# Attention in groups of four units, with denominators in four column tiles and reciprocals spread by DMA

### What does this kernel compute?

```python
q = (jnp.einsum('btk,ok->bto', x, Wq) / scale).reshape(b, t, H, hd)   # scale = 1024 ** 0.25
kk = (jnp.einsum('btk,ok->bto', x, Wk) / scale).reshape(b, t, H, hd)
v = jnp.einsum('btk,ok->bto', x, Wv).reshape(b, t, H, hd)
att = jax.nn.softmax(jnp.einsum('bthd,bshd->bhts', q, kk), axis=-1)
a = jnp.einsum('bhts,bshd->bthd', att, v).reshape(b, t, k)
x = _layernorm(x + jnp.einsum('btk,ok->bto', a, Wu) + bu)
...
x_scale = jnp.maximum(jnp.max(jnp.abs(x), axis=-1, keepdims=True), 1e-6) / 127.0
x_q = jnp.clip(jnp.round(x / x_scale), -128, 127).astype(jnp.int8)
f = (x_q @ weight_q.T) * x_scale * weight_scale + bias
out = _layernorm(x + f)
```

### What does the change do?

Attention now goes by groups of four units: the values of four units in one visit, and their denominators in another. A denominator matmul has 32 columns of ones instead of 64, and four of them (two units, two heads each) go to four 32-column positions of the array; `den_ps` so holds, for each head, two partial sums, each 32 times over. VectorE copies `den_ps` to SBUF, two DMAs lay one row of each tile out over 64 partitions by 8, VectorE adds the partial sums and takes the reciprocal, one DMA writes it to a DRAM tensor, and two more spread it over the 64 rows of each head. ScalarE has no part in it any more. Exponential tiles go from five to seven, staging tiles from three to two, but the first 24 loads may also use eight slices of the still unused `k_sb`, so that ten are in flight. The filler starts at slot 73 of 257 and then goes on without gaps, the transposes are cut into two slots, and the early loads of the second sequence are spread out, each with its cast two groups later.

```diff
-NE = 5
-NST = 3
+NE = 7
+NST = 2
+N_WIDE = 24
+BUFFER = [i % (NST + 8) if i < N_WIDE else i % NST for i in range(len(LOADS))]
...
-F_SLOTS = [("tr", 0, 8), ("f0", 0, 2), ("f0", 2, 5), ("f0", 5, 8),
+F_SLOTS = [("tr", 0, 4), ("tr", 4, 8), ("f0", 0, 4), ("f0", 4, 8),
            ("f1", 0, 2), ("f1", 2, 4), ("f1", 4, 6), ("f1", 6, 8)]
...
+    out = [[] for _ in range(73)]
+    for tg in range(1, 4):
+        c0 = 16 * seq + 4 * (tg - 1)
+        for kind, c in chunk_blocks(c0, c0 + 3, c0 - 1 if tg > 1 else None, False):
+            out += [[(c, *part, 0)] for part in (U_SLOTS if kind == "U" else F_SLOTS)]
...
+    for q in range(128):
+        n = n0 + 4 * q
+        yield ("scores", n)
+        yield from fill.slot(slots[2 * q], 2)
+        if q % 4 == 2 and q >= 4:
+            yield ("recip", n // 16 - 1)
+        yield ("scores", n + 1)
+        if q > 0:
+            yield ("values", n - 4)
+        yield ("scores", n + 2)
+        if q > 0:
+            yield ("dens", n - 4)
+            if q % 4 == 0:
+                yield ("dens_out", n // 16 - 1)
+        yield ("scores", n + 3)
+        yield from fill.slot(slots[2 * q + 1], 2)
+        if q % 4 == 3 and q >= 4:
+            yield ("normalise", n // 16 - 1)
...
@@ the DMA queue (SyncE) @@
+                elif what == "dens_out":
+                    m = at[0]
+                    s.wait_ge(den_dve, m + 1)
+                    if m >= 1:
+                        s.wait_ge(recip_dve, m)
+                    s.dma_start(out=den_cols[:, 0:8], in_=den_rows[0:64:32, :]
+                                ).then_inc(den_cols_in, 16)
+                    s.dma_start(out=den_cols[:, 8:16], in_=den_rows[64:128:32, :]
+                                ).then_inc(den_cols_in, 16)
+                elif what == "recip":
+                    m = at[0]
+                    s.wait_ge(recip_dve, m + 1)
+                    if m >= 1:
+                        s.wait_ge(rden_in, 32 * m)
+                        s.wait_ge(norm_dve, m)
+                    s.dma_start(out=rec_dram.rearrange("h (k j) -> (h k) j", j=8),
+                                in_=rec_cols[:]).then_inc(rec_out, 16)
+                    s.wait_ge(rec_out, 16 * (m + 1))
+                    for h in range(2):
+                        s.dma_start(out=rden[64 * h:64 * h + 64, :],
+                                    in_=rec_dram[h:h + 1, :].to_broadcast([64, 512])
+                                    ).then_inc(rden_in, 16)
...
@@ TensorE @@
+            def dens(n):
+                for i in (n, n + 2):
+                    first, last = i % 16 == 0, i % 16 == 14
+                    for k in range(4):
+                        mm = te.matmul(den_ps[32 * k:32 * k + 32, :], ones[:],
+                                       exp_tile(i + k // 2)[:, 512 * (k % 2):512 * (k % 2) + 512],
+                                       start=first, stop=last, tile_position=(0, 32 * k),
+                                       skip_group_check=True)
+                mm.then_inc(dens_pe, 1)
...
@@ ScalarE @@
-                    sc.activation(out=lnd[:], in_=den_ps[:], func=AF.Ln).then_inc(ln_act, 1)
...
-                    sc.activation(out=rden[:], in_=lnd[:], func=AF.Exp, scale=-1.0
-                                  ).then_inc(recip_act, 1)
...
@@ VectorE @@
+                v.tensor_copy(out=den_rows[:], in_=den_ps[:]).then_inc(den_dve, 1)
...
+                v.tensor_tensor(out=den_cols[:, 0:8], in0=den_cols[:, 0:8],
+                                in1=den_cols[:, 8:16], op=ALU.add).then_inc(sum_dve, 1)
...
+                v.reciprocal(out=rec_cols[:], in_=den_cols[:, 0:8]).then_inc(recip_dve, 1)
```

More of the change, by code:

```diff
@@ L46 @@
 CAST = {what: i + 1 for i, what in enumerate(LOADS)}
+N_WIDE = 24
+BUFFER = [i % (NST + 8) if i < N_WIDE else i % NST for i in range(len(LOADS))]
+BEFORE = [max((j for j in range(i) if BUFFER[j] == b), default=None)
+          for i, b in enumerate(BUFFER)]
+USE = [BUFFER[:i].count(b) for i, b in enumerate(BUFFER)]
 def v_groups(seq):
@@ L80, in __init__ @@
     def __init__(self):
-        self.norms = [[], []]
+        self.norms = [[], [], []]
         self.ends = [[], [], []]
@@ L90, in slot @@
             if hi == 8 and piece == "u1":
-                self.norms[1].append(c)
+                self.norms[lag].append(c)
                 if c + 1 < 32:
@@ L104, with attention_slots @@
            ("u1", 0, 2), ("u1", 2, 4), ("u1", 4, 6), ("u1", 6, 8)]
-F_SLOTS = [("tr", 0, 8), ("f0", 0, 2), ("f0", 2, 5), ("f0", 5, 8),
+F_SLOTS = [("tr", 0, 4), ("tr", 4, 8), ("f0", 0, 4), ("f0", 4, 8),
            ("f1", 0, 2), ("f1", 2, 4), ("f1", 4, 6), ("f1", 6, 8)]
-def slots_of(blocks):
-    out = [[(c, *part, 0)] for kind, c in blocks for part in (U_SLOTS if kind == "U" else F_SLOTS)]
-    return [[]] * (64 - len(out)) + out
+def attention_slots(seq):
+    out = [[] for _ in range(73)]
[3 more added lines that the diff above has]
+            out += [[(c, *part, 0)] for part in (U_SLOTS if kind == "U" else F_SLOTS)]
+    return out
 def whole_pieces(blocks):
@@ L121, in whole_pieces, with load @@
             yield from ((c, "tr"), (c, "f0"), (c, "f1"))
+def load(u):
+    yield ("load", u)
+    yield ("cast", u)
 def projections(seq, fill):
@@ L127, in projections @@
         for u in range(N_SEQ0):
-            yield ("load", u)
+            yield from load(u)
         yield ("xres", 0)
@@ L142, in projections @@
             for t in range(4):
-                yield ("load", CAST["wk", 1, t] - 1)
+                yield from load(CAST["wk", 1, t] - 1)
         if g == 31:
             for t in range(4, 8):
-                yield ("load", CAST["wk", 1, t] - 1)
+                yield from load(CAST["wk", 1, t] - 1)
         if 32 <= g < 64 and g % 4 == 3:
-            yield ("load", CAST["wq", 1, (g - 32) // 4] - 1)
+            yield from load(CAST["wq", 1, (g - 32) // 4] - 1)
         if pieces and (g % 4 == 3 or g % 4 == 1 and pieces[0][1] == "tr"):
@@ L157, in attention @@
     n0 = 512 * seq
[L158 to L177, removed]
+    slots = attention_slots(seq)
+    early = []
+    if seq == 0:
+        first = CAST["x", 1, 0, 0] - 1
+        early = ([(4 + 3 * i, first + i) for i in range(8)] +
+                 [(68 + 6 * i, first + 8 + i) for i in range(4)] +
+                 [(100 + 6 * i, first + 12 + i) for i in range(4)])
+    for q in range(128):
[16 more added lines that the diff above has]
+            yield ("normalise", n // 16 - 1)
+        for at, u in early:
+            if q == at:
+                yield ("load", u)
+            if q == at + 2:
+                yield ("cast", u)
+    yield from fill.slot(slots[256], 2)
     yield ("values", n0 + 508)
-    yield ("values", n0 + 510)
+    yield ("dens", n0 + 508)
+    yield ("dens_out", n0 // 16 + 31)
     yield ("recip", n0 // 16 + 31)
@@ L235, in build_program @@
     ident = nc.dram_tensor("ident", [128, 128], BF16, kind="ExternalInput").ap()
+    rec_dram = nc.dram_tensor("rec_dram", [2, 512], F32, kind="Internal").ap()
     out = nc.dram_tensor("out", [NSEQ, T, D], F32, kind="ExternalOutput").ap()
@@ L248, in build_program @@
         stage = [sb(f"stage{i}", 1024, F32) for i in range(NST)]
-        exp4 = sb("exp4", 1024, BF16)
-        lnd = sb("lnd", 512, F32)
+        exp_more = sb("exp_more", 3072, BF16)
+        den_rows = sb("den_rows", 512, F32)
+        den_cols = sb("den_cols", 16, F32)
+        rec_cols = sb("rec_cols", 8, F32)
         rden = sb("rden", 512, F32)
@@ L260, in build_program @@
         ident_sb = sb("ident_sb", 128, BF16)
-        ones = sb("ones", 64, BF16)
+        ones = sb("ones", 32, BF16)
         nhalf = sb("nhalf", 1, F32)
@@ L280, in build_program @@
         setup_pool = S("setup_pool")
-        stage_in = [S(f"stage_in{i}") for i in range(NST)]
+        stage_in = [S(f"stage_in{i}") for i in range(NST + 8)]
         cast_pool = S("cast_pool")
@@ L287, in build_program @@
         exp_act = S("exp_act")
-        values_pe = S("values_pe")
-        ln_act = S("ln_act")
-        recip_act = S("recip_act")
+        dens_pe = S("dens_pe")
+        den_dve = S("den_dve")
+        den_cols_in = S("den_cols_in")
+        sum_dve = S("sum_dve")
+        recip_dve = S("recip_dve")
+        rec_out = S("rec_out")
+        rden_in = S("rden_in")
         norm_dve = S("norm_dve")
@@ L306, in exp_tile @@
             i = n % NE
-            return exp4.ap() if i == 4 else wring[:, 4096 + 1024 * i:4096 + 1024 * i + 1024]
+            if i < 4:
+                return wring[:, 4096 + 1024 * i:4096 + 1024 * i + 1024]
+            return exp_more[:, 1024 * (i - 4):1024 * (i - 4) + 1024]
         def proj_bank(g):
@@ L328, in staged @@
         def staged(u):
-            s = stage[u % NST]
+            b = BUFFER[u]
+            if b >= NST:
+                return k_sb.ap().bitcast(F32)[:, 1024 * (b - NST):1024 * (b - NST) + 1024]
+            s = stage[b]
             return s.ap().bitcast(I8)[:, 0:1024] if LOADS[u][0] == "w8" else s[:]
```

(51 more changed lines are left out.)

### What does the profiler show before the change?

The page is one execution under the profiler, slowest core; times in us unless marked ns, Lnnn a source line. Parts: engine busy times, 40 slices in busy tenths (PEclk is TensorE's granted clock), DMA queues, the critical chain, the costliest instruction groups (busy, mean ns, idle before and its releaser), DMA issues.

```text
span 1629.9 us, 26805 instructions; the slowest of 8 cores (1625.4 to 1629.9 us)
## 1 busy us (share of the span) xinstructions
PE 1479.7 (91%) x8960; PEld 533.4 (33%) x8960; DVE 521.6 (32%) x768; ACT 1103.1 (68%) x1249; POOL 301.3 (18%) x294
## 2 busy tenths in 40 slices
PE   5999988898999999999999998889999999999843
PEld 1444422222333333333444432223333333333311
DVE  0112100003434343444455410001433433343565
ACT  0111299997999999998111129999999999999500
POOL 3323100004111221312332200000211221021141
PEclk8999999999999999999999999999999999999977
DMA  8544100003011110201532000000000100100110
GB/s 247 166 130 129 27 1 1 1 1 130 27 40 66 40 40 27 78 27 65 156 104 94 37 14 1 1 1 14 27 27 27 40 27 27 40 27 27 40 52 39
DMA packets 23746, 84.07 MB, mean 52 GB/s; under 512 B 2752, under 2 KB 3776, under 8 KB 23616
## 3 DMA queue, kind: packets, MB, share of 16 engines
q1 hardware_dynamic: 23616, 82.36, 15.4%
HBM read 65.57 MB, written 16.78 MB: 51 GB/s over the span
## 4 chain that ended last, share of the span: by engine, by line
PE 73%; ACT 10%; issue 6%; DVE 4%; DMA 4%; POOL 1%; ACTq 0%; SPq 0%; DVEq 0%; POOLq 0%
PE sc_ps L491 16%; PE sc_ps L476 14%; PE op_ps L510 13%; PE den_ps L520 10%; ACT wring L595 7%; PE p_ps L561 7%; PE p_ps L554 6%; PE sc_ps L436 6%; DMA stage<-x_f 2%; ACT exp L595 2%; ACT rden L608 2%; DMA stage<-wv 1%; PE sc_ps L561 1%; DVE z L692 1%; PE p_ps L557 1%
## 5 line engine op out<-in xcount | busy, mean ns | idle before, releaser
L595 ACT ACTIVATE wring<-sc_ps 128x1024 bf16<-128x1024 f32 x820 | 806.0, 1027 | 74.8 <-PE sc_ps L493 73.5
L491 PE MATMUL sc_ps<-unit,k_sb 64*128 64x512 bf16 x1024 | 394.0, 386 | 60.7 <-ACT wring L595 39.6
L493 PE MATMUL sc_ps<-unit,k_sb 64*128 64x512 bf16 x1024 | 396.9, 388 | 0.0
L512 PE MATMUL op_ps<-wring,v_sb 128*64 128x512 bf16 x820 | 272.0, 393 | 0.0
L510 PE MATMUL op_ps<-wring,v_sb 128*64 128x512 bf16 x820 | 271.9, 393 | 0.0
L520 PE MATMUL den_ps<-wring,ones 128*64 128x512 bf16 x820 | 262.1, 381 | 0.0
L522 PE MATMUL den_ps<-wring,ones 128*64 128x512 bf16 x820 | 262.0, 381 | 0.0
L491 PEld LDWEIGHTS sc_ps<-unit,k_sb 64*128 64x128 bf16 x1024 | 94.6, 93 | 462.1 <-issue 459.8
L476 PE MATMUL sc_ps<-unit,wring 128*128 128x512 bf16 x1024 | 223.5, 379 | 0.0
L595 ACT ACTIVATE exp<-sc_ps 128x1024 bf16<-128x1024 f32 x204 | 209.4, 1027 | 15.3 <-PE sc_ps L493 14.7
L436 PE MATMUL sc_ps<-wring,unit 128*128 128x512 bf16 x512 | 121.8, 399 | 23.3 <-POOL wring L390 18.7
(11 more groups left out here) (66 smaller groups left out, 1549.6 us busy)
## 6 DMA issues: line engine op xcount, KB each, us to landing
stage<-x_f SPq DMA_DIRECT2D x32, 512.0 KB, 5.8
xb<-x_tm SPq DMA_DIRECT2D x32, 512.0 KB, 3.3
out<-z SPq DMA_DIRECT2D x32, 512.0 KB, 2.6
stage<-wv SPq DMA_DIRECT2D x16, 512.0 KB, 5.2
stage<-wk SPq DMA_DIRECT2D x16, 512.0 KB, 5.7
stage<-wq SPq DMA_DIRECT2D x16, 512.0 KB, 5.6
stage<-wu SPq DMA_DIRECT2D x8, 512.0 KB, 4.8
stage<-w SPq DMA_DIRECT2D x8, 128.0 KB, 2.4
```

Of the source, the lines that this page charges most:

```text
L491: te.matmul(sc_ps[n % 2][:, 0:512], k_sb[0:64, ko:ko + 128], q[0:64, 512 * j:512 * j + 512], start=True, stop=True)
L493: te.matmul(sc_ps[n % 2][:, 512:1024], k_sb[64:128, ko:ko + 128], q[64:128, 512 * j:512 * j + 512], start=True, stop=True).then_inc(scores ...
L512: te.matmul(op[64:128, :], v_sb[:, vo + 64:vo + 128], ex[:, 512:1024], start=first, stop=last, tile_position=(0, 64), skip_group_check=True)
L595: sc.activation(out=exp_tile(n), in_=sc_ps[n % 2][:], func=AF.Exp).then_inc(exp_act, 1)
```

### What were the times without the change?

| what | before |
|---|---|
| time, median of 3 runs | 1634.01 us (1631.39 to 1691.87) |
| profiled execution: time, span of the slowest core | 1631.49 us, 1629.9 us |
| busy: PE, ACT, DVE, POOL | 1479.7, 1103.1, 521.6, 301.3 us |
| mean granted TensorE clock by core | 0.974 to 0.979 |
| 0 to 70 us: PE busy, DMA share | 46.73 us, 0.73 |
| 570 to 690 us (with filler): PE, ACT busy | 118.32, 110.59 us |
| chain that ended last: PE, ACT | 73%, 10% |

### Faster or slower?

Change in run time: -1.5%.

The kernel takes 1606.97 us (median of 4 runs, 1605.08 to 1607.99) against 1632.7 us before; the ratio is 0.9849, 95% interval 0.9825 to 0.9872. That is 26 us less, where 94 were forecast. One run of before in the chip's slower state, 1691.87 us, is in the median and not in the ratio, by which the gain is 25 us.

The account below looks back on a forecast made before the run. TensorE was taken to bound attention beside filler, ACT the quarter without; 1634 less 85 (TensorE), 23 (ACT) and 6 (start), plus 20 set against the gain, gave 1540 us, range 1500 to 1595.

Parts of the forecast that it names:

- the 20 us set against the gain: In attention: 20 us added for ACT's waits at four-row values visits, transfers holding VectorE, and unhidden transfers at attention's ends.
- the ends of the attention: At each end of attention nothing hides the reciprocals' three transfers; counted within the 20 us added.
- the slowest case: VectorE stands at every multiplication, PE waits about 2 us for each of 64 heads, tiles stream no faster: near 1650 us.
- TensorE's gain: Attention beside filler: a group of four takes 3.88 us instead of 4.34; 92 groups a sequence, 85 us less in all.
- ScalarE's gain: Attention without filler: ACT loses two passes a head, 1.27 us for nine heads; 11 us a sequence, 23 in all.
- the visits of four values rows: In attention, PE and ACT being so even, these visits make ACT wait at times; counted within the 20 us added.
- the start: Idle start of the kernel: ten loads in flight give some 6 us.

### Why was the prediction wrong?

1540 us was forecast and 1607 measured, a gain of 26 us for 94. The direction was right and the gain of the tiles nearly; one step carries most of the miss.

**The step that failed is the 20 us set against the gain.** The forecast said that the reciprocals come through three transfers "which can hold VectorE", counted that with ScalarE's waits and the ends of the attention as 20 us in all, and kept VectorE's standing in every head for the slowest case only. What the 20 us had to cover came to 68: 41.1 in the stage with filler, which come back when the wait for the reciprocals is taken out (792.9 to 751.8), and 27.2 at the two ends of attention. The main cause of the small gain is this standing. Beside the filler VectorE stood some 5.5 us in front of each multiplication, 241.0 us at 44 of them, where before it waited at none. Its program reaches the multiplication right behind the reciprocal, the spread values land 5.4 us later, and all that lies behind in its queue, evictions and statistics of the filler, stands with it. It then needed 33.9 us for two heads, where TensorE needs 32.3 (an estimate from undisturbed groups). With the same instructions and transfers, but a multiplication that needs none of their results, the kernel took 1562.01 us: the wait costs 45 us. With the multiplication moved behind one more piece of VectorE's work it took 1579.39. With one more transfer in the chain it took 1673.41.

One more part of this chain was not tried by itself. In 24 of the 46 heads beside filler VectorE's sum of the two halves took 1.20 to 1.95 us instead of 0.15, each time under an addition of GpSimd, some 38 us in all. The run without the wait still has such sums (45.4 us for all 64, 48.4 after), so they cost little where VectorE has slack; how much of the 41.1 us they make where it has none is open.

The signs were on the page before. The transfers that end in the multiplication of the same head have a length: a load of 128 KB took 2.4 us to land and the residual's load 3.3, which makes the two behind the reciprocal some 5 to 6 us (an estimate from these two rows). The order of work says how little VectorE has to do in that time. Neither VectorE's share (32%) nor its waits for TensorE (70.6 and 66.1 us behind two kinds of evictions) promised room there: its slack lay elsewhere in its queue.

**TensorE's gain was sized nearly rightly.** Forecast: 0.46 us less in a group of four, 85 us in all. Groups that nothing disturbs came to 3.94 us instead of 4.34, 0.40 less, which is 74 us for 184 groups, and the stage with filler took 72.6 us less once VectorE no longer waited (824.4 to 751.8). With the wait it took 31.5 less. The Trainium skill, TensorE: Matmul & The Clock Gate, in the section on packing small matmuls, says that matmuls at different tile positions run at the same time in the array. The trace agrees: eight 32-column matmuls in 0.55 us, four of 64 columns in 0.53.

**ScalarE's gain was sized too high.** Forecast: 23 us from two passes less in each of nine heads without filler, 1.27 us a head; measured 9.2 (300.8 to 291.6). Only eight heads of each attention had their passes in this stage, and a pair held ScalarE up 1.00 us (0.48 and 0.52 from the start of each to that of the next pass, before, at 252.88 and 254.26 us), which makes 16. Four exponentials more, at 0.92 us, came into the stage, because the filler starts one slot later; the stage with filler has them less. And ScalarE stood 19.2 us for scores instead of 17.5: the visits of four values rows, which the forecast feared, cost next to nothing here. They would have with the old denominators: in that order ScalarE stood 30.1 us in this stage, which took 324.7 us.

**The ends cost more, the start gave more.** The first exponential starts 9.9 us earlier (forecast 6). Between the attentions 11.6 us more went by and behind the second 15.6. Behind the second, 8.5 come back without the wait for the reciprocals; what makes the rest was not tried. The 11.6 us between the attentions hardly come back without it (214.6 to 214.0), but they are gone with the old denominators (203.9). The traces show two things there. With the wait, TensorE stands 8.3 us for an eviction (`xqT`) that lies in VectorE's queue behind the last head's multiplication. Without it, the loads for the second sequence are late: SyncE's program issues them behind the transfers of the last head, the first one 11.6 us behind the start of the last exponential (729.06 against 717.5), and with the old denominators 15.9 us ahead of it (749.03 against 764.9). That these loads take the place of the wait was not tried.

Together, for the span of the profile: 9.9 and 9.2 and 31.5 gained, 11.6 and 15.6 lost, is 23.4 us, the difference of the two spans (1629.9 and 1606.5).

### What carries over to other kernels?

Moving work from a busy engine to DMA is free only where the engine that takes the result has other work queued behind the request: lay the length of the chain beside what that engine does in between, and place the use later, not only the request earlier. An engine busy 39% can pace a kernel if its program holds one long wait in each round; look at its waits in that stage, not at its share. A queue that issues transfers in order is held in the same way: loads that stand behind such a chain come late. And two engines joined by two buffers want their work in small even pieces: with the old, long denominators, grouping left ScalarE standing 30.1 us instead of 17.5 in the stage in which it was the limit.

### What did the runs show of the hardware?

The sum of the two halves of the denominators, 8 numbers on each of 128 partitions, takes VectorE 0.148 us at best, 0.168 in the median and 1.953 at worst. The 24 long ones (1.20 us and more) each end within 0.04 us of an addition of GpSimd that had begun before them. The timeline of after:

```profile
410.70 1.94 DVE L689 TENSOR_TENSOR den_cols<-den_cols 128x8 f32<-128x8 f32 x1
```

```profile
410.27 2.35 POOL L492 TENSOR_TENSOR y<-y,bia_sb 128x1024 f32<-128x1024 f32 x1 [1.56 <-DVE xq L747]
```

VectorE's tiny sum ends at 412.64, GpSimd's addition at 412.62. The Trainium skill, SBUF — State Buffer, in the section on the two separate sides, says that a VectorE operation with two SBUF inputs and a GpSimd operation that reads SBUF exclude each other for a whole instruction; the trace agrees. In these 24 heads of 64 the chain got 1.0 to 1.8 us longer by it, some 38 us in all; what that costs the kernel was not tried (the run without the wait still has these sums).

Small transfers are not short: 4 KB to DRAM took 1.42 us, and the two reads of 128 KB that spread it over 128 partitions 3.06, and with issue and waits between them 5.4 us went by from the reciprocal to the product.
